# Short segments in the node stage, x_hat written by ScalarE, h1's gathers placed between the y_hat scatters

**Trace summary.** How to read it: one execution, slowest core, us unless ns; L and a number is a source line. 1 busy time by engine, 2 the same in 40 slices (tenths; PEclk the granted TensorE clock), 3 DMA queues, 4 the chain that set the end, 5 groups by cost and what they waited for, 6 DMA issues and landing times.

```text
span 10328.9 us, 21781 instructions
## 1 busy us (share of the span) xinstructions
PE 475.4 (5%) x2054; PEld 224.2 (2%) x2054; DVE 2212.0 (21%) x2321; ACT 1060.5 (10%) x1579; POOL 7437.7 (72%) x7050
## 2 busy tenths in 40 slices
PE   0000000000000000000463000000000000000000
PEld 0000000000000000000121000000000000000000
DVE  5421111110001111111462222222222222222222
ACT  0010000000000000000232111110111111111110
POOL 6677777777777777776314777777777777777776
PEclk9999999999999999999786555555555555555555
DMA  3321111111111111111695222222222222222221
GB/s 84 102 53 42 37 34 37 38 38 38 38 38 38 38 38 38 38 37 36 257 384 213 64 60 58 59 61 61 61 61 61 61 61 61 61 60 61 61 61 33
DMA packets 315210, 711.76 MB, mean 69 GB/s; under 512 B 150288, under 2 KB 209117, under 8 KB 294446
## 3 DMA queue, kind: packets, MB, share of 16 engines
q0 software_dynamic: 230048, 250.74, 14.1%
q1 hardware_dynamic: 84989, 459.15, 11.6%
q10 hardware_dynamic: 144, 1.61, 0.0%
HBM read 316.82 MB, written 393.07 MB: 69 GB/s over the span
## 4 chain that ended last, share of the span: by engine, by line
POOL 64%; issue 25%; DMA 4%; another core or an unknown queue 3%; DVE 2%; ACT 0%; PE 0%; POOLq 0%; SPq 0%; ACTq 0%; DVEq 0%
POOL arena L552 63%; DMA layer_rows<-arena 4%; DVE ps L925 1%; POOL dst_score_at_starts L585 1%; POOL aggregate_nodes L552 1%; DVE dst_score_of_edge L948 0%; PE ps L816 0%; PE ps L817 0%; ACT arena L668 0%; ACT arena L703 0%; DVE arena L1066 0%; DVE arena L1088 0%; DMA attention_weights<-in_L_gnn_attn_w 0%; DMA last_dst_of_block<-dst_float 0%
## 5 line engine op out<-in xcount | busy, mean ns | idle before, releaser
L552 POOL DMA_INDIRECT arena<-layer_rows,edge_row_index x6448 | 6853.9, 1063 | 2153.5 <-issue 2098.1
L995 DVE TENSOR_TENSOR arena<-arena,ps 128x62 f32<-128x62 f32 x52 | 13.9, 268 | 3421.6 <-DMA arena<-layer_rows,edge_row_index 3421.6
L1119 DVE TENSOR_TENSOR h_nodes<-arena,ps 128x124 f32<-128x124 f32 x52 | 19.4, 373 | 2989.0 <-DMA arena<-layer_rows,edge_row_index 2989.0
L618 POOL DMA_INDIRECT y_hat_at_starts<-aggregate_nodes,start_index x98 | 96.4, 984 | 434.6 <-ACT aggregate_nodes L709 327.0
L659 ACT ACTIVATE ps<-arena 128x62 f32<-128x62 f32 x52 | 11.8, 226 | 3551.8 <-issue 3550.3
L738 ACT ACTIVATE ps<-arena 128x62 f32<-128x62 f32 x52 | 11.8, 226 | 3470.3 <-issue 1911.6
L1113 DVE TENSOR_TENSOR_SCAN ps<-arena,ps 128x2016 f32<-128x2016 f32 x52 | 226.8, 4362 | 404.2 <-issue 336.6
L816 PE MATMUL ps<-weights_a,arena 128*128 128x512 bf16 x588 | 254.5, 433 | 220.6 <-ACT arena L703 111.6
L817 PE MATMUL ps<-weights_b,arena 128*128 128x512 bf16 x588 | 246.6, 431 | 0.0
L837 PE MATMUL ps<-identity,arena 128*32 128x128 f32 x104 | 31.6, 407 | 4409.1 <-issue 3960.5
L552 POOL DMA_INDIRECT aggregate_nodes<-layer_scans,last_edge_index x196 | 189.2, 965 | 62.0 <-issue 59.1
(11 more groups left out here) (196 smaller groups left out, 2209.1 us busy)
## 6 DMA issues: line engine op xcount, KB each, us to landing
layer_rows<-arena SPq DMA_DIRECT2D x98, 2107.0 KB
arena<-layer_rows,edge_row_index POOLq DMA_INDIRECT x6448
layer_scans<-arena SPq DMA_DIRECT2D x52, 1085.0 KB
y_hat_at_starts<-zeros SPq DMA_DIRECT2D x52, 992.0 KB
arena<-y_hat_at_starts SPq DMA_DIRECT2D x52, 992.0 KB
layer_scans<-arena SPq DMA_DIRECT2D x52, 992.0 KB
even_odd_relation<-arena SPq DMA_DIRECT2D x1, 3224.0 KB
even_odd<-even_odd_relation SPq DMA_DIRECT2D x52, 62.0 KB
```

The costliest lines, as they stand in the source:

```text
L552: pool.indirect_dma_start(tile, None, table, bass.IndirectOffsetOnAxis(ap=index, axis=0)) \
```

**Timings so far.**

| | before |
| --- | --- |
| median of three runs, us | 10330.61 (10328.87 to 10331.94) |
| the profiled execution's own time, us | 10330.13 |
| its span in the profile, us | 10328.9 |
| POOL (GpSimd) busy, us | 7437.7 (72% of the span) |
| DVE (VectorE) busy, us | 2212.0 (21%) |
| ACT (ScalarE) busy, us | 1060.5 (10%) |
| PE (TensorE matmul) busy, us | 475.4 (5%) |

**Reference program.**

```python
x = x + _L0_gnn_ref(h, L0_gnn_attn_w, src, dst)      # layer 0: attention over the edges
h = jnp.maximum(_layernorm(x, axis=-1), 0.0)          # h1
# layer 1, for each edge with relation etype (86 relations, 16 bases):
x, y, c = h[src], h[dst], w_comp[etype]
xb = jnp.einsum('ei,bio->ebo', x, weight)
msg = jnp.einsum('eb,ebo->eo', c, xb)
x_hat = x @ A1_w.T + A1_b
y_hat = y @ A2_w.T + A2_b + rel_emb[etype]
a = jnp.tanh(jax.nn.relu(jnp.sum(x_hat * y_hat, axis=-1) / scale))
nei = jax.ops.segment_sum(a[:, None] * msg, dst, num_segments=N)
curr = h[src[last_e]] @ self_loop_weight              # last_e: the last edge of each node
h_new = jnp.where((in_deg > 0)[:, None], nei + curr, jnp.zeros_like(nei))
```

**Modification.** The segments shrink from 15 columns to 3, so six segments of 3 and one of 80, and each `finish` moves ahead accordingly; ScalarE's h1 store then stands ahead of column 15. The 98 gathers of h1 no longer stand in one block at column 75: GpSimd waits for the h1 store at column 21 (counted from 0) and issues one or two gathers ahead of each scatter from there on. ScalarE copied x_hat (32 elements) from PSUM into `xs`, and VectorE spread it over the 43 row pairs of the table buffer; now ScalarE writes all 1376 elements from PSUM itself, and VectorE's copy is gone.

```diff
--- before.py
+++ after.py
@@ -209,7 +209,6 @@
         place_at[0] = TB * RELS * W1
         hsp = take([J + 1, P], bf16)
         hT = take([TB, P], bf16)
-        xs = take([TB, D])
         xc = zeros[:, 0:JQ * D].rearrange("p (j c) -> p j c", c=D)
         sq = zeros[:, JQ * D:2 * JQ * D].rearrange("p (j c) -> p j c", c=D)
 
@@ -342,9 +341,10 @@
         s_out = sem("s_out")
         s_out_d = sem("s_out_d")
 
-        SEG = -(-J // CHUNKS // TB) * TB
+        SEG = TB
         SEGS = [SEG] * (CHUNKS - 1) + [J - SEG * (CHUNKS - 1)]
         assert all(SEG * (c + 1) < JQ * (c + 2) for c in range(CHUNKS - 1))
+        FIRST = SEG * (CHUNKS - 1) + TB
         whole = P - 1
         cuts = [(0, 112), (112, 124), (124, 127)]
         e_rest, n_rest = E - whole * T, N - whole * J
@@ -475,7 +475,7 @@
 
             def store_table(b, n):
                 sp.wait_ge(s_ev_act, 6 * n + 12)
-                sp.wait_ge(s_ev_dve, 4 * n + 8)
+                sp.wait_ge(s_ev_dve, 3 * n + 6)
                 sp.dma_start(t_j[:, bass.ds(n, 1), :].rearrange("p a c -> p (a c)"),
                              tb[:, b, :, :].rearrange("p r c -> p (r c)")).then_inc(s_tb[b], 16)
 
@@ -610,10 +610,10 @@
 
             pool.wait_ge(s_zero1_d, 16 * GROUPS)
             for j in range(J):
-                if j == SEG * (CHUNKS - 2):
+                if j == FIRST:
                     pool.wait_ge(s_h1_d, 16)
-                    for i in range(J):
-                        gather(curr[:, i, :], h1_d, srclast[:, i:i + 1], s_hl)
+                for i in range(max(0, (j - FIRST) * J // (J - FIRST)), max(0, (j + 1 - FIRST) * J // (J - FIRST))):
+                    gather(curr[:, i, :], h1_d, srclast[:, i:i + 1], s_hl)
                 pool.wait_ge(s_ev_act, 6 * j + 12)
                 pool.indirect_dma_start(z1_d, bass.IndirectOffsetOnAxis(ap=scat[:, j:j + 1], axis=0),
                                         yhat[:, j, :], None, bounds_check=EP - 1, oob_is_err=False) \
@@ -704,7 +704,9 @@
                                    ps[:, q, :].rearrange("p (r c) -> p r c", c=D),
                                    ACT.Copy).then_inc(s_ev_act, 1)
                 act.wait_ge(s_pnode, n + 2)
-                act.activation(xs[:, b, :], ps[:, 6, 0:D], ACT.Copy).then_inc(s_ev_act, 1)
+                act.activation(tb[:, b, :, D + 1:W1].rearrange("p (r a) c -> p r a c", a=2),
+                               ps[:, 6, 0:D].rearrange("p (a c) -> p a c", a=2).unsqueeze(1)
+                               .to_broadcast([P, RP, 2, HD]), ACT.Copy).then_inc(s_ev_act, 1)
                 act.activation(tb[:, b, :, D], ps[:, 6, 2 * D:CN], ACT.Copy).then_inc(s_ev_act, 1)
                 act.activation(yhat[:, bass.ds(n, 1), :].rearrange("p a c -> p (a c)"), ps[:, 6, D:2 * D],
                                ACT.Copy).then_inc(s_ev_act, 1)
@@ -810,7 +812,7 @@
                     if q % 2 == 0:
                         pe.wait_ge(s_ev_act, 6 * n + q // 2 + 1)
                     else:
-                        pe.wait_ge(s_ev_dve, 4 * n + q // 2 + 1)
+                        pe.wait_ge(s_ev_dve, 3 * n + q // 2 + 1)
                     cols = min(PB, RELS - q * PB) * D
                     at = slice(q * 512, q * 512 + cols)
                     nc.tensor.matmul(ps[:, q, 0:cols], hT[:, b, 0:P], wa[:, at], start=True, stop=False)
@@ -1076,7 +1078,7 @@
             finish(1)
 
             v.memset(one[:, 13:14], 0.0).then_inc(s_tb_free, TB)
-            v.memset(one[:, 14:15], 0.0).then_inc(s_ev_dve, 4)
+            v.memset(one[:, 14:15], 0.0).then_inc(s_ev_dve, 3)
             def slot(n, b):
                 v.wait_ge(s_tb_free, n + 1)
                 for q in (1, 3, 5):
@@ -1084,10 +1086,6 @@
                     v.wait_ge(s_pbank, 6 * n + q + 1)
                     v.tensor_copy(tb[:, b, q * PB:q * PB + rels, 0:D],
                                   ps[:, q, 0:rels * D].rearrange("p (r c) -> p r c", c=D)).then_inc(s_ev_dve, 1)
-                v.wait_ge(s_ev_act, 6 * n + 10)
-                v.tensor_copy(tb[:, b, :, D + 1:W1].rearrange("p (r a) c -> p r a c", a=2),
-                              xs[:, b, :].rearrange("p (a c) -> p a c", a=2).unsqueeze(1)
-                              .to_broadcast([P, RP, 2, HD])).then_inc(s_ev_dve, 1)
 
             for c in range(CHUNKS):
                 if 1 <= c < CHUNKS - 1:
```

**Forecast.** The prediction took table stores to bound the freely running node stage, whose length adds in full to the time. Block -126, gathers' DMA time +8, delayed slots +10 gave -108 us, so 10222 us, range 10190 to 10275.

**Outcome.** Run time went down by 1.1%.

| | before | after |
| --- | --- | --- |
| median, us | 10330.44 (10328.87 to 10331.94) | 10212.09 (10211.45 to 10212.79) |
| the profiled execution's span, us | 10328.9 | 10210.8 |

The change makes the kernel faster by 118.4 us: ratio 0.9886, 95% interval 0.9873 to 0.9898. The prediction was 10222 us, 10190 to 10275.

The account below looks back on a forecast made before the run.

Parts of the forecast that it names:

- Table stores bound the stage where it runs freely, 5.2 us a slot: Node stage, running freely: DMA engines 1.00 busy at 412 GB/s, a 2107 KB table store takes about 5.2 us with gaps.
- The block costs 126 us: Column 75's 98 gathers: scatters 74 to 97 take 245.7 us, against 120 at 5.2 us a slot; about 126 to win.
- The spread gathers cost 8 us of DMA time and 10 us of delayed slots: Node stage after the change: 0.06 of the block's 125 us as DMA time, about 8, plus 10 us for delayed slots.
- The `finish` calls are worth nothing either way: Node stage: the five calls hold VectorE up as before, only earlier, so nothing gained or lost.
- x_hat moves and nothing is gained or lost; ScalarE's write takes 1.3 to 1.6 us and its slot 3.9: Node-stage slots: VectorE loses a 1.59 us copy; ScalarE's slot grows to about 3.9 us, still under the store's 5.2.
- The way to the other side: Node stage: every gather brings the standstill and ScalarE's write takes 2.5 us, giving 10355 us; slower by over 0.2%: 0.05.

**Why the prediction was right, and which of its terms were off.**

The prediction was 10222 us; the kernel took 10212.09, from 10330.44. The main cause is that the 98 gathers of h1 no longer stand in one block. While GpSimd issued them back to back at column 75, the slots of the node stage nearly stood still for about 120 us, and layer 1's gathers on GpSimd cannot start until the last table store has landed. The run that shows it alone: in the old kernel with only the gathers (and ScalarE's wait for them) left out, 10217.13 us beside 10334.99 for the kernel before, 117.9 us less. And the changed kernel with only the block put back, at column 21, took 10325.88. So the mechanism was right. Of the terms, the cost of the spread gathers was far too large and the cost of the block too large, and these two errors cancelled in part; the closeness of the sum is partly luck.

- "Table stores bound the stage where it runs freely, 5.2 us a slot." The bound holds, with the DMA engines 1.00 busy, but a slot takes a little longer: 5.37 us over 57 slots in a row without gathers or `finish` (the changed kernel with the block put back at column 21), and 5.37 to 5.40 in the kernel before in stretches well clear of a `finish`. That the stores bound it is also why most of ScalarE's and VectorE's trade did not matter.
- "The block costs 126 us." In the kernel before, 23 slots took 245.7 us. Without the gathers the same 23 slots took 128.9, so the block cost 116.8 us. The term was 9 us too large: 4 because free slots take 5.37 us and not 5.2, and 5 because the `finish` at column 75 was counted in it, which the change does not remove but moves.
- "The spread gathers cost 8 us of DMA time and 10 us of delayed slots." This is the largest miss. In the changed kernel the 77 slots from column 20 to 97 took 416.9 us; at 5.37 us they would take 413.4. So the gathers cost 3.5 us in all, 0.05 us a slot, against 18. The 8 us came from a busy share of 0.06 in a stretch in which the block was already ending (12 gathers in 20 us). A full 20 us of the block with next to no table store in it has 17 gathers and 0.10, so by that way of counting it would even be 12 us. The bytes are the better guide: with the gathers left out the kernel before read 315.22 MB instead of 316.82, and 1.6 MB at 410 GB/s take 3.9 us (an estimate). The Trainium skill, "DMA: Bandwidth & Descriptors", section "Issuing engines are not separate DMA queues", says that DMAs of different engines run on the same 16 DMA engines and interleave. By that rule gathers beside full stores must cost something, and the trace agrees with its 0.05 us a slot at a DMA share of 0.99 to 1.00.
- "The `finish` calls are worth nothing either way." This holds to about 1 us. Over 5.37 us a slot, the kernel before loses 19 us from column 2 to 74 for four of them, and the one at column 75 costs 5.4 more (read in the kernel without the gathers). The changed kernel loses 23.0 us for all five, from column 2 to 20 (119.6 us for 18 slots).
- "x_hat moves and nothing is gained or lost; ScalarE's write takes 1.3 to 1.6 us and its slot 3.9." The write takes 1.39 us. With this part alone the kernel took 10327.64 us, ratio to before 0.9992 (0.9983 to 1.0002): no difference by the interval, at most some 7 us of quicker refilling after a `finish`. What of it is left when the `finish` calls stand three slots apart, no run here separates. Slots that run free of the stores lie 3.2 us apart, so 3.9 was too high.
- The way to the other side, a standstill with every gather whatever stands between, did not happen: at 2.3 issues in 5.4 us the others keep their pace.

The sum as read from the traces: 116.8 us off for the block, 3.5 back for the spread gathers, 1.3 off for the `finish` calls and x_hat together, 3 off at the stage's two ends and 0.5 behind it make 118.1, as the profiled spans show (10328.9 to 10210.8). Against the forecast of 108 that is 14.5 us more from the spread gathers, 1.3 from the `finish` calls and 3.5 from the rest, less the 9 by which the block was priced too high. Each of these is read from single traces and is good to a microsecond or two.

What stays open is what in the gathers holds the other engines up. It is not GpSimd being busy: with memsets in place of the gathers, GpSimd busier still, the slots ran at full pace and the kernel took 10228.82 us (each memset was waited for, which the gathers were not). It is not the bandwidth of the DMA engines, which were 0.22 busy under a block, and a table store that started under one still ran at up to 438 GB/s. It is not the register arithmetic of rolled loops: with the slots under the block written out the kernel took 10330.96 us. Nor does the trace show instructions being loaded: from 5435 to 5550 us its instruction queues carried no packet in the kernel before. What the traces do show is where the time goes. Under the block in the kernel before, ScalarE and VectorE start the second and third eviction of a slot 9 to 11 us after their last instruction (read at 5485 to 5507 us), although the matmul that each waits for ended some 40 us before; TensorE starts 0.05 us after the eviction that frees its bank. So the delay sits between a met wait and the next instruction on ScalarE and VectorE. What in the gathers makes it, their descriptors, their completions or their issuing without a wait between, no run here tells.

**What to carry to other kernels.**

A long run of indirect DMAs issued back to back from GpSimd can cost its full length even where GpSimd has time to spare (it was busy 7.9 of 40 us in the free stage): beside a stage in which TensorE, ScalarE and VectorE hand work to each other, 98 gathers at 1.25 us stopped that stage, and cost 117 us where they issued for 123. Place such gathers one or two at a time between issues that wait on the stage anyway; spread so, all 98 cost 3.5 us here, while groups of 14 cost 4.5 us each. To price such a block, take the stretch under it and compare it with as many units of work at the free pace, and mind what else stands in that stretch (here a `finish` of 5 us) if the change only moves it. Take the free pace from many slots (5.2 or 5.37 us made 4 us over 23 slots), and price small transfers beside a full stage by their bytes and not by the busy share that they show alone.

**What the runs showed of the hardware that was not expected.**

- The standstill sets in late: in the old kernel's block at column 75, whose gathers begin at 5425.5 us, the matmuls keep their pace to about 5434 us, and under a group of 14 ScalarE keeps its own for 8 us. From then on a slot takes over 40 us instead of 5.4: ScalarE's first evictions of two slots running start at 5439.1 and 5480.4 us in the old kernel, and at 5448.5 and 5492.6 in the one with those slots written out.
- Under the block the granted clock is 0.50, TensorE's lower level (1.2 GHz), after it had little to do; that is a result of the standstill, not its cause, as matmuls then come in pairs of 0.61 us each with pauses of 3 to 5 us between the pairs.
- GpSimd's own gathers do not suffer: 1.25 us apart and 0.94 us each throughout the block. In layer 0, where VectorE works beside them on SBUF, single gathers take up to 1.94 us in the stretch read (3000 to 3030 us), and there VectorE's chain of short instructions is not held up (eight in 1.9 us, and ScalarE's next one starts 0.04 us after the last of them, which it waits for). So gathers do not stop the others everywhere; what sets the two stages apart was not tried.
